# Context values projected during the routing of a two-layer transformer kernel

### Which function is being tuned?

```python
x = ln1(x + attn(x, x, sa0))          # 16 heads, causal
x = ln2(x + attn(x, ctx, ca0))        # 16 heads, 1024 keys
x = ln3(x + moe(x))                   # 8 experts, top 2
x = x + mha(x, x, sa1)                # 4 heads of 64
x = x + swiglu(x, samlp)
q, k, v = x @ wq, ctx @ wk, ctx @ wv  # ca1: keys, values from ctx
x = x + softmax(q @ k.T / 8) @ v @ wo
x = x + swiglu(x, camlp)
```

### What does the change do?

The value projections of ca1 move from the start of ca1 into the `moe` step, each behind the keys of its unit of context; ScalarE copies them over the piece of `ctxT` they were made from, and the products read them there. TensorE's `ranks` follow the second unit's keys. The low parts of the keys are made by a second ScalarE copy and a subtraction on GpSimd, whose eight subtractions stand ahead of its scatters. The stores of the first two units stand ahead of SyncE's wait for the slot list. The router's second exponential follows the first unit's keys on ScalarE. In ca1 the stack transfers go by batch and chunk, and the queries of batch 1 are projected behind units 2 and 5. The diff:

```diff
--- before.py
+++ after.py
@@ -244,18 +244,18 @@
     insert(8, ("load", "mlp_sa1"))
     insert(29, ("prepare", "sa1"))
     parts["B"] = segment(["sa1"], inserts, 4)
-    parts["C"] = segment(["ca1"], {36: [("load", "mlp_ca1")], 56: [("prepare", "ca1")]}, 6)
+    parts["C"] = segment(["ca1"], {2: [("split", "ca1", "q", 1, 0)], 5: [("split", "ca1", "q", 1, 1)],
+                                   36: [("load", "mlp_ca1")], 56: [("prepare", "ca1")]}, 6)
     steps = start + parts["A"][2] + [("load", "wca1"), ("route", 1), ("moe",)]
     steps += [("combine", 0), ("stats", "moe", 0), ("centre", "moe", 0), ("combine", 1)]
     steps += [("turn", "moe", 0), ("stats", "moe", 1)] + split_steps("sa1", "k", 0)
     steps += [("centre", "moe", 1)] + split_steps("sa1", "q", 0) + [("turn", "moe", 1), ("v", "sa1", 0)]
     steps += [("split", "sa1", "k", 1, 0), ("split", "sa1", "q", 1, 0)]
     steps += parts["B"][2] + [("mlp", "sa1")]
-    for u in range(B * SE // S):
-        steps += stack_steps("ca1", "k", u)
-    for u in range(B):
-        steps += split_steps("ca1", "q", u)
-    steps += [("v", "ca1", u) for u in range(B * SE // S)]
+    for b in range(B):
+        for c in range(DC):
+            steps += [("stack", "ca1", "k", u, c) for u in range(b * SE // S, (b + 1) * SE // S)]
+    steps += split_steps("ca1", "q", 0)
     steps += parts["C"][2] + [("mlp", "ca1"), ("out",)]
     return steps, parts
 
@@ -273,6 +273,11 @@
     if _s[0] == "moe":
         SPLITS += [("ca1", "k", _v, _c) for _v in range(B * SE // S) for _c in range(DC)]
 SPLIT_NO = {j: i for i, j in enumerate(SPLITS)}
+
+
+def by_scalar(key):
+
+    return key[0] in ("split", "v") and key[1] == "ca1" and (key[0] == "v" or key[2] == "k")
 
 
 def program(nc, io, known):
@@ -449,6 +454,9 @@
             return b * a.KT + kt
 
         def v_head(a, tile, h):
+            if a.name == "ca1":
+                at = tile * P + h % 2 * 64
+                return ctxT[:, h // 2, at:at + 64]
             if a.layer:
                 return vx[:, tile * D + h * 64:tile * D + h * 64 + 64]
             return vx[:, tile * 272 + h * 17:tile * 272 + h * 17 + 32]
@@ -497,6 +505,9 @@
         def a_slot(key):
             return a_bank[a_turn.get(key, 0)]
 
+        def a_freed(key):
+            return act_done.when(("freed",) + key) if by_scalar(key) else a_free.when(key)
+
         def b_slot(key):
             return b_bank[b_turn.get(key, 0)]
 
@@ -517,7 +528,7 @@
             def take_a(key):
 
                 if len(a_keys) >= 2:
-                    pe.wait_ge(*a_free.when(a_keys[-2]))
+                    pe.wait_ge(*a_freed(a_keys[-2]))
                 a_keys.append(key)
                 return a_bank[(len(a_keys) - 1) % 2]
 
@@ -708,7 +719,10 @@
                 if kt == 0:
                     if before(name, b, g):
                         pe.wait_ge(*act_done.when(("evict",) + before(name, b, g)))
-                    once("a_free", a_free, ("v", name, (b + 1) * a.nk // S - 1))
+                    if name == "ca1":
+                        once("act_done", act_done, ("freed", "v", name, (b + 1) * a.nk // S - 1))
+                    else:
+                        once("a_free", a_free, ("v", name, (b + 1) * a.nk // S - 1))
                 pe.wait_ge(*b_free.when(("unit", SEGMENT[name], n0 + block - 1)))
                 w = P // a.G
                 for j in range(a.G):
@@ -826,11 +840,12 @@
                                            start=True, stop=True)
                         mm.then_inc(*a_full.next(("b2", b)))
 
-                ranks()
-
                 for u in range(B * SE // S):
                     for c in range(DC):
                         project_chunk("ca1", "k", u, c)
+                    if u == 1:
+                        ranks()
+                    project_tok(("v", "ca1", u), wset[ATT_NO["ca1"] % 2][:, 2], ctxT, u * S)
                 once("b2", load["b2"], "all")
                 share_of_b2()
                 slot_turn(0)
@@ -956,14 +971,10 @@
                 key = ("split", name, which, u, c)
                 i = SPLIT_NO[name, which, u, c]
                 dve.wait_ge(*act_done.when(("high", i)))
-                if a.layer:
-                    dve.tensor_tensor(parts_r[:, i % 2, 1, :], a_slot(key)[:, 0:S], parts_r[:, i % 2, 0, :].bitcast(F32),
-                                      ALU.subtract).then_inc(*a_free.next(key))
-                else:
-                    bias = biasT[name[:2] + "_b" + which]
-                    dve.scalar_tensor_tensor(out=parts_r[:, i % 2, 1, :], in0=a_slot(key)[:, 0:S], scalar=bias[:, c:c + 1],
-                                             in1=parts_r[:, i % 2, 0, :].bitcast(F32), op0=ALU.add, op1=ALU.subtract)\
-                       .then_inc(*a_free.next(key))
+                bias = biasT[name[:2] + "_b" + which]
+                dve.scalar_tensor_tensor(out=parts_r[:, i % 2, 1, :], in0=a_slot(key)[:, 0:S], scalar=bias[:, c:c + 1],
+                                         in1=parts_r[:, i % 2, 0, :].bitcast(F32), op0=ALU.add, op1=ALU.subtract)\
+                   .then_inc(*a_free.next(key))
 
             def values(name, u):
                 a = ATTENTIONS[name]
@@ -1183,9 +1194,6 @@
                     link(dve.tensor_tensor(place[:, :, :], chosen[:, k], rank[:, 0:NT, :], ALU.mult))
                     link(dve.tensor_reduce(placed[:, k, :], place[:, :, :], AX.X, ALU.add))
                 dve.tensor_copy(place_no[:, :, :], placed[:, :, :]).then_inc(*vec.next("places"))
-                for u in range(B * SE // S):
-                    for c in range(DC):
-                        split("ca1", "k", u, c)
                 def low_x(s):
 
                     dve.wait_ge(*act_done.when(("slot x", s)))
@@ -1354,8 +1362,9 @@
                 if i >= 2:
                     act.wait_ge(*part_out[i % 2].when(i - 2))
                 if ATTENTIONS[name].layer:
-                    act.activation(parts_r[:, i % 2, 0, :], a_slot(key)[:, 0:S], ACT.Identity)\
-                       .then_inc(*act_done.next(("high", i)))
+                    act.activation(parts_r[:, i % 2, 0, :], a_slot(key)[:, 0:S], ACT.Identity).then_inc(*act_done.next())
+                    act.activation(parts_f[:, i % 2, 1, :], a_slot(key)[:, 0:S], ACT.Identity)\
+                       .then_inc(*act_done.next(("freed",) + key))
                 else:
                     if i == 0:
                         act.wait_ge(*load["bias"].when("all"))
@@ -1426,11 +1435,17 @@
             def experts_step():
                 act.wait_ge(*vec.when("logits"))
                 act.activation(lg[:, :, :], lg[:, :, :], ACT.Exp).then_inc(*act_done.next("router_exp"))
-                act.wait_ge(*vec.when("gap"))
-                act.activation(small[:, 3, :], small[:, 3, :], ACT.Exp).then_inc(*act_done.next("gap_exp"))
                 for u in range(B * SE // S):
                     for c in range(DC):
                         high_part("ca1", "k", u, c)
+                    if u == 0:
+                        act.wait_ge(*vec.when("gap"))
+                        act.activation(small[:, 3, :], small[:, 3, :], ACT.Exp).then_inc(*act_done.next("gap_exp"))
+                    key = ("v", "ca1", u)
+                    act.wait_ge(*a_full.when(key))
+                    act.activation(ctxT[:, :, u * S:(u + 1) * S].rearrange("p c (t j) -> p t c j", j=P),
+                                   a_slot(key)[:, :].rearrange("p (t c j) -> p t c j", t=TB, c=DC), ACT.Identity)\
+                       .then_inc(*act_done.next(("freed",) + key))
 
                 def high_x(s):
 
@@ -1642,6 +1657,14 @@
 
             def experts_step():
 
+                for u in range(B * SE // S):
+                    for c in range(DC):
+                        key = ("split", "ca1", "k", u, c)
+                        low = parts_r[:, SPLIT_NO[key[1:]] % 2, 1, :]
+                        pool.wait_ge(*act_done.when(("freed",) + key))
+                        pool.tensor_tensor(low, parts_f[:, SPLIT_NO[key[1:]] % 2, 1, :], parts_r[:, SPLIT_NO[key[1:]] % 2, 0, :].bitcast(F32),
+                                           ALU.subtract).then_inc(*pool_done.next(("low",) + key))
+
                 pool.wait_ge(*vec.when("places"))
                 pool.wait_ge(*filled.when("all"))
                 for t in range(NT):
@@ -1704,7 +1727,10 @@
             def store_parts(name, which, u, c):
                 i = SPLIT_NO[name, which, u, c]
                 cols = (slice(None), slice(c * P, (c + 1) * P), slice(u * S, (u + 1) * S))
-                sp.wait_ge(*a_free.when(("split", name, which, u, c)))
+                if ATTENTIONS[name].layer:
+                    sp.wait_ge(*pool_done.when(("low", "split", name, which, u, c)))
+                else:
+                    sp.wait_ge(*a_free.when(("split", name, which, u, c)))
                 if ATTENTIONS[name].layer:
                     scr = scratch_kr
                 else:
@@ -1806,9 +1832,12 @@
 
```

(5 more changed lines are left out.)

### Where does the old version spend its time?

The page is one execution under the profiler, slowest core; times in us unless marked ns, Lnnn a source line. Parts: engine busy times, 40 slices in busy tenths (PEclk is TensorE's granted clock), DMA queues, the critical chain, the costliest instruction groups (busy, mean ns, idle before and its releaser), DMA issues. The chain is left out here.

```text
span 1188.5 us, 15262 instructions
## 1 busy us (share of the span) xinstructions
PE 996.8 (84%) x5709; PEld 636.8 (54%) x5709; DVE 657.2 (55%) x1012; ACT 532.2 (45%) x974; POOL 100.2 (8%) x86
## 2 busy tenths in 40 slices
PE   5887788888887987567999996378989989999898
PEld 3443345343333322336999996145557855554586
DVE  2543455755877670345676763455446337765643
ACT  1243343244775578115878782234324331335321
POOL 4000002002000100040000002600001030000200
PEclk9597899689999799677999998579979999999899
DMA  8896825174400000155766752103000081020001
GB/s 173 174 146 123 145 78 90 26 117 108 116 2 2 1 1 1 37 200 186 244 225 219 225 184 85 49 1 107 1 1 1 1 173 40 1 107 1 1 1 36
DMA packets 77624, 101.84 MB, mean 86 GB/s; under 512 B 18760, under 2 KB 53328, under 8 KB 77296
## 3 DMA queue, kind: packets, MB, share of 16 engines
q1 hardware_dynamic: 76016, 96.68, 32.1%
q0 software_dynamic: 1536, 4.20, 1.1%
HBM read 78.44 MB, written 25.69 MB: 88 GB/s over the span
## 5 line engine op out<-in xcount | busy, mean ns | idle before, releaser
L997 DVE TENSOR_REDUCE negmax<-a_bank 128x2 f32<-128x1024 f32 (+2 forms) x240 | 259.4, 1113 | 72.8 <-PE a_bank L638 25.8
L1404 ACT ACTIVATE probs<-b_bank 128x512 f32<-128x512 f32 (+1 forms) x302 | 163.9, 589 | 192.7 <-PE b_bank L681 66.1
L718 PE MATMUL o_bank<-probs,vx 128*32 128x512 f32 (+2 forms) x636 | 133.5, 631 | 3.5 <-ACT probs L1404 3.5
L638 PE MATMUL a_bank<-arena_r 48*128 48x512 f32 (+3 forms) x384 | 89.3, 490 | 48.0 <-DVE negmax L997 20.2
L693 PE MATMUL b_bank<-arena_r 50*128 50x512 f32 (+3 forms) x384 | 92.9, 481 | 26.0 <-ACT probs L1404 15.6
L693 PEld LDWEIGHTS b_bank<-arena_r 50*128 50x128 f32 x384 | 40.8, 201 | 111.3 <-ACT probs L1404 63.4
L787 PE MATMUL b_bank<-parts_r,arena_r 128*128 128x256 f32 x720 | 90.3, 285 | 1.9 <-ACT probs L1462 1.3
L638 PEld LDWEIGHTS a_bank<-arena_r 48*128 48x128 f32 x384 | 41.0, 210 | 92.3 <-DVE negmax L997 37.7
L787 PEld LDWEIGHTS b_bank<-parts_r,arena_r 128*128 128x128 f32 x720 | 88.5, 193 | 2.5 <-ACT probs L1462 1.5
L799 PE MATMUL a_bank<-arena_r 128*128 128x256 f32 x720 | 89.7, 284 | 0.0
L799 PEld LDWEIGHTS a_bank<-arena_r 128*128 128x128 f32 x720 | 87.2, 192 | 0.0
(11 more groups left out here) (183 smaller groups left out, 1435.1 us busy)
## 6 DMA issues: line engine op xcount, KB each, us to landing
arena<-in_L_xattn_e_w SPq DMA_DIRECT2D x30, 1024.0 KB, 5.4
arena_r<-scratch_k SPq DMA_DIRECT2D x72, 128.0 KB, 5.2
scratch_k<-parts_r SPq DMA_DIRECT2D x12, 512.0 KB, 4.8
arena_r<-scratch_q SPq DMA_DIRECT2D x48, 128.0 KB, 6.0
arena_r<-scratch_kr SPq DMA_DIRECT2D x24, 256.0 KB, 10.0
scratch_q<-parts_r SPq DMA_DIRECT2D x8, 512.0 KB, 6.2
scratch_kr<-parts_r SPq DMA_DIRECT2D x8, 512.0 KB, 3.0
sent<-in_ctx SPq DMA_DIRECT2D x15, 256.0 KB, 5.0
```

The source lines that it names most:

```text
L638: mm = pe.matmul(pair[:, e * S:e * S + n], q, k, start=True, stop=not a.causal)
L718: mm = pe.matmul(o_bank[at:at + w, q0:S], v_head(a, v_tile(a, b, kt), g * a.G + j), p, start=(kt == 0), stop=(kt == a.KT - 1), tile_positi ...
L997: dve.tensor_reduce(negmax[:, gi % 2, half, qt, j:j + a.per_job], scores, AX.X, ALU.max, negate=True).then_inc(*a_free.next(step))
L1404: act.activation(prob_bufs[n % ring][:, 0:w], b_slot(key)[:, 0:w], ACT.Exp, scale=a.scale)\
```

### What were the times without the change?

| what | value |
|---|---|
| time, median of 3 runs (lowest, highest) | 1195.36 us (1189.88, 1211.36) |
| time of the profiled execution, and its span | 1190.98 us, 1188.5 us |
| TensorE busy | 996.8 us, 84% |
| VectorE busy | 657.2 us, 55% |
| ScalarE busy | 532.2 us, 45% |
| GpSimd busy | 100.2 us, 8% |
| mean granted TensorE clock | 0.899 |
| issues `arena_r<-scratch_kr` | 24 of 256.0 KB, median 10.0 us to landing |

### What happened to the run time?

Run time went up by 0.64%.

The changed kernel takes 1200.9 us, median of 32 runs (1193.23 to 1210.85), against 1194.01 us before in 32 runs (1189.41 to 1213.32). The ratio of the two is 1.0064, with a 95% interval of 1.0041 to 1.0087: slower, by two thirds of a per cent. The profiled execution has a span of 1194.1 us (1188.5 before).

What follows compares the result with a forecast made beforehand. The prediction took the router's wait for GpSimd's 16 scatters and TensorE's projections at the start of ca1 as bounds. A 15 us loss less an 8 us gain gave +7 on 1191 to 1195: 1200 us, range 1187 to 1213.

Steps and rivals of the forecast that it cites:

- the subtractions put off the scatters by 18 us: Router: eight GpSimd key subtractions ahead of the scatters move the first scatter from 516.8 to about 535, by 18 us.
- the price is the wait for the keys: Router, GpSimd: waiting for the keys is the cost, with the last subtraction placed near 535.
- 1.2 was expected: Router, GpSimd: a key subtraction of a quarter of 2048 columns should take 1.2 us.
- the keys have two part buffers, each freed only by its store: Router: reason given for the keys' wait; ScalarE had already waited 5.5 us on one such buffer.
- the path from scatter to slot turn gets 3 to 4 us shorter: Router: first scatter to first slot turn, 30.4 us before, shortens by 3 to 4 us without stores and weight loads beside it.
- 15 forecast: Router: net loss of 15 us, from later scatters and a shorter path to the first slot turn.
- ca1 reaches its first maxima 16 us sooner: Start of ca1: maxima wait for batch 0's first six key transfers, landing near 967 instead of 982.9, freeing 16 us.
- the colder start takes back 3 us: Start of ca1: a start at the lower clock after the new wait for keys takes back about 3 us.
- the queries among the units 5 us: ca1: batch 1's queries between units hold an A bank through ScalarE and VectorE, priced at 5 us.
- later slots keep their pace: Experts' slots after the first: no change in pace.
- VectorE's relief is worth nothing: Router: taking the subtractions off VectorE gains nothing, as the scatters, not VectorE, end the wait.

### Why was the prediction right?

The main cause of the slower time is the order of work on GpSimd. In the changed kernel its eight key subtractions stand ahead of the 16 scatters that the experts' first slot waits for. The first scatter came 34.3 us after the start of the routing matmuls instead of 14.0 us, though its places were ready at 22.1 us, and the first slot 60.7 us instead of 44.4 us after them. With only six of the scatters moved between the last subtractions, and the same work otherwise, the slot came at 53.0 us and the kernel took 0.9958 of the time before instead of 1.0064. With the places ready 3.0 us earlier and GpSimd's order left alone the slot still came at 61.0 us, and the ratio was 1.0065.

The order on GpSimd is not the whole of the delay. The places came 8.4 us later than in the kernel before, as the ranks and an exponential stand behind keys, and the subtractions held the first scatter back for another 12.3 us. With the six scatters moved it started as soon as its places were there, at 22.4 us. So, as an estimate from these times, the order on GpSimd accounts for some 12 of the 20.3 us, and the late places would have cost up to 8 us without it. With all of the router's old order put back, and only the value projections kept, the slot came at 47.3 us.

The prediction was 1200 us, slower by a little; measured were 1200.9 us. Its steps:

- It said that the subtractions put off the scatters by 18 us, and that the price is the wait for the keys, not the subtractions' own time. Right in size: the scatters moved by 20.3 us, 2 more than forecast. The subtractions took 1.26 us each (1.2 was expected from a longer one of 4.7 us), 10 us in all, but the last one ended 34.1 us after the start of the routing matmuls. The Trainium skill says of these queues, in "PSUM — Partial Sum Buffer", section "Engine vs sequencer instructions": "ScalarE/VectorE/GpSimdE queues are strict FIFO." The trace agrees: the first scatter started 0.19 us after the end of the last subtraction and 12.3 us after its places.
- It gave as the reason for that wait that the keys have two part buffers, each freed only by its store. Not borne out: by the profile, ScalarE's copies of the keys waited for no store. All eight waits before them (7.9 us together) ended with TensorE's projections, and TensorE, with a value projection behind each pair of key chunks, delivered a pair every 6.9 to 8.3 us. The prediction had the value projections between the keys as well, and so came near the size. It did not count the later places, which stayed hidden behind the subtractions.
- It said that without stores and weight loads beside it the path from scatter to slot turn gets 3 to 4 us shorter. Right in size: 26.3 us for 30.4 us. The 16 scatters themselves took longer, 21.0 us from the first to the last start for 19.3 us; what got shorter is the stretch behind them, 5.3 us for 11.1 us. That this comes from the missing stores and weight loads was not tested by itself. The router lost 16.3 us against 15 forecast. With the router's old order and the value projections kept, 2.9 us of it stayed, and 13.4 us went.
- It said that ca1 reaches its first maxima 16 us sooner. Right: 16.6 us. The value projections (14.1 us) and batch 1's queries (5.4 us) left TensorE, and the wait that then ended last was the keys' landing, 10.3 us after the start of the transfers; 11 us had been estimated.
- It said that the colder start takes back 3 us and the queries among the units 5 us. This term was undersized: the first batch of ca1 took 11.1 us longer, not 8. With the queries projected before the maxima again, that stretch shrank from 101.6 to 96.0 us, so 5.6 us are the queries', of which 2.1 us come back as a later start. The other 5.5 us go with the clock: with the queries ahead the stretch still had a mean of 0.93 granted, against 1.00 in the kernel before, while TensorE's idle time in it was only 0.5 us more (2.9 for 2.4 us). In the changed kernel the first 10 us ran at 0.66, which is the cold start and 3.4 us of full speed; what is left came in later dips (0.90 to 0.93 in four of the windows behind it) that the prediction did not have.
- It said that later slots keep their pace, and left the rest as it was. Nearly: from the first slot turn to the key loads it took 405.2 us for 408.8 us, at a clock of 0.93 for 0.91. All five kernels with the value projections in the router measured 403.4 to 406.1 us there. No run here tells what in the change this comes from, or whether the one profile of the kernel before was at the slow end.
- It said that VectorE's relief is worth nothing. Right as far as the trace shows: in the changed kernel VectorE stood idle 17.6 us for the scattered tokens, right where its subtractions had been taken away.

That the sum came within 1 us is partly luck. The stage between was 3.6 us shorter, which was not forecast; ca1's first batch lost 3.1 us more than forecast and the router 1.3 us more, and the first maxima came 0.6 us sooner. These errors cancel to 0.2 us.

So by the profiles moving the value projections, with the router's old order kept, was a gain: 6.3 us from the routing on, 3.3 us of them in the stage that nothing explains. The timing leaves it open, at 0.9964 of the time before with an interval of 0.9919 to 1.0008. In the change as it was made, the router ate it.

### What carries over to other kernels?

Work that is moved to an engine with much idle time (GpSimd was 8% busy) costs what it makes that engine's next critical instruction wait for, and this includes every wait inside the moved work. Before moving it, find what the engine's queue holds behind it: here 10 us of subtractions spread over 26 us stood ahead of the scatters on which the next stage hung. Look at the engines ahead of it as well: here the pace of the subtractions was that of TensorE's projections, two engines away. Filling an idle stretch of one stage pays only if it shortens the longest wait of another stage and does not lengthen its own. When a gain and a loss of 16 us meet, compare the lengths between the same events, as the totals of busy time show neither.

### What did the runs show of the hardware?

- The part of the program before the routing, the same in all six kernels, took 501.3 to 513.9 us in their profiles, with a mean granted TensorE clock of 0.84 to 0.88. This is more than the whole effect of the change, so the change could be read only from stage lengths and from the ratio over many runs.
- TensorE's clock also fell in stretches in which the profile shows the engine without a pause. In the changed kernel with the queries ahead, two stretches of 10 us in ca1, from 1040 and from 1070 us, were granted 0.83 while TensorE was busy for 10.0 and 8.9 us of them and without a pause in the 30 us ahead of the first; these are windows of that kernel:

```profile
1030.00:1040.00 10.00, 10.00 (x40) 5.59 (x40) 7.81 (x11) 4.13 (x8) 0.00 (x0) 1.00 0.00 0
1040.00:1050.00 10.00, 10.00 (x45) 5.85 (x44) 5.30 (x13) 2.88 (x5) 0.00 (x0) 0.83 0.00 0
1050.00:1060.00 10.00, 10.00 (x43) 5.47 (x42) 7.58 (x10) 3.82 (x7) 0.00 (x0) 1.00 0.01 2
```

  A mean of 0.83 is a part of the stretch at 1.2 GHz and the rest at 2.4 GHz. Why it fell there, and not at all in that stage of the kernel before, no run here tells.
- A scatter took long where it met a long subtraction of VectorE. In the changed kernel one of the 16 took 2.74 us, the one at 539.75, while VectorE subtracted 128x2048 from 539.37 to 541.66. The other three kernels with such a meeting each have one long scatter there too (2.73, 2.28 and 2.74 us). In the kernel before and in the one with the router's old order the same subtraction came after the last scatter had begun, and none took over 1.24 us; the usual scatter took 0.96 us. The long one put off those behind it by some 1.8 us. No run tested this coincidence by itself.
- The coincidence has its like on the other side. Where GpSimd made the keys' subtractions, one of VectorE's small operations on 128x8 took 1.17 us from 512.24, ending with the subtraction that GpSimd ran from 512.12 to 513.38; in the kernel before the same operation took 0.17 us.
